# Projection weights multiplied by the conditional weights once per head group, raw tiles spread over the groups, and ten closing tiles in the last group

**Profile.** One profiled execution on the slowest core, in us unless ns is written; L12 is line 12 of the kernel. 1 busy time (PEld: TensorE's weight loads), 2 busy tenths in 40 slices (PEclk: granted clock), 3 DMA queues, 4 the chain that ended last, 5 costly groups with the idle time before them and its releaser, 6 DMA issues.

```text
span 2065.7 us, 29450 instructions
## 1 busy us (share of the span) xinstructions
PE 1750.4 (85%) x10703; PEld 894.4 (43%) x10703; DVE 1734.0 (84%) x1740; ACT 1706.9 (83%) x1842; POOL 1687.9 (82%) x722
## 2 busy tenths in 40 slices
PE   4678978899989898988898889889798888998766
PEld 4464534454445444543443444334344344443332
DVE  4348888898999889888898999899799998898757
ACT  0037899899999999889998999899898998898716
POOL 3027889888988999889988999899788998898756
PEclk9899999999999999998999999989999999999877
DMA  6421021221122213222232222222122112222165
GB/s 193 149 59 47 17 60 32 84 74 37 33 57 54 65 33 89 84 83 57 83 87 63 63 53 54 68 58 63 37 56 71 52 36 82 58 62 57 47 209 183
DMA packets 130956, 147.17 MB, mean 71 GB/s; under 512 B 27996, under 2 KB 78172, under 8 KB 130396
## 3 DMA queue, kind: packets, MB, share of 16 engines
q1 hardware_dynamic: 130812, 145.29, 24.6%
HBM read 54.28 MB, written 30.93 MB: 41 GB/s over the span
## 4 chain that ended last, share of the span: by engine, by line
PE 32%; ACT 25%; DVE 21%; issue 11%; POOL 6%; SPq 3%; DMA 2%; DVEq 0%; POOLq 0%; ACTq 0%
ACT yb L878 9%; DVE gb L1226 8%; DVE gb L1293 7%; ACT yb L880 7%; ACT gb L843 7%; PE sc L1067 6%; PE ov L1045 6%; PE dn L1045 5%; PE it L977 3%; POOL yb L799 3%; PE it L961 3%; SPq L535 3%; PE it L990 3%; PE it L957 2%; DVE stage L1151 1%
## 5 line engine op out<-in xcount | busy, mean ns | idle before, releaser
L799 POOL TENSOR_TENSOR yb<-yb 128x1024 f32<-128x1024 f32 x544 | 1494.3, 2758 | 295.5 <-DVE gb L1293 279.1
L1293 DVE TENSOR_TENSOR gb<-sc,yb 128x1024 f32<-128x1024 f32 x544 | 662.5, 1218 | 155.2 <-ACT yb L880 150.2
L1226 DVE TENSOR_TENSOR gb<-gb,yb 128x1024 f32<-128x1024 f32 x544 | 767.2, 1411 | 0.7 <-POOL yb L799 0.6
L878 ACT ACTIVATE yb<-sc 128x1024 f32<-128x1024 f32 x544 | 550.5, 1012 | 184.8 <-PE sc L1067 89.8
L1067 PE MATMUL sc<-qmv,kst 128*128 128x512 f32 (+3 forms) x1280 | 468.5, 449 | 179.4 <-DVE gb L1293 164.0
L880 ACT ACTIVATE yb<-yb 128x1024 f32<-128x1024 f32 x544 | 575.7, 1058 | 17.3
L843 ACT ACTIVATE gb<-gb 128x1024 f32<-128x1024 f32 x544 | 566.4, 1041 | 0.0
L1067 PEld LDWEIGHTS sc<-qmv,kst 128*128 128x128 f32 x1280 | 225.3, 199 | 488.8 <-DVE gb L1293 341.4
L1045 PE MATMUL ov<-gb,vv 128*32 128x512 f32 (+3 forms) x2560 | 322.2, 587 | 21.1 <-DVE den L1242 16.0
L1045 PE MATMUL dn<-gb,ones 128*32 128x512 f32 (+3 forms) x2560 | 307.5, 563 | 0.0
L957 PE MATMUL it<-hT,wT 128*128 128x512 f32 x496 | 238.2, 598 | 2.9 <-ACT area L855 1.2
(11 more groups left out here) (137 smaller groups left out, 1119.1 us busy)
## 6 DMA issues: line engine op xcount, KB each, us to landing
qmv<-stage SPq DMA_DIRECT2D x384, 64.0 KB
kst<-stage SPq DMA_DIRECT2D x384, 64.0 KB
area<-in_x_dram SPq DMA_DIRECT2D x58, 256.0 KB, 2.9
wT<-wT_d SPq DMA_DIRECT2D x7, 768.0 KB, 4.4
h_d<-area SPq DMA_DIRECT2D x16, 256.0 KB, 2.6
hT<-h_d SPq DMA_DIRECT2D x4, 1024.0 KB, 6.2
o_d<-oT SPq DMA_DIRECT2D x4, 1024.0 KB, 4.5
oT<-o_d SPq DMA_DIRECT2D x16, 256.0 KB, 3.3
```

Of the source, the lines that this page charges most:

```text
L799: pool.tensor_tensor(y, y, y, ALU.mult).then_inc(s_y2, 1)
L878: act.activation(yview(n), sc[:, n % SLOTS], ACT.Square).then_inc(s_s2, 1)
L1226: dve.tensor_tensor(gview(n), gview(n), yview(n), ALU.add).then_inc(s_num, 1)
L1293: dve.tensor_tensor(gview(n), sc[:, n % SLOTS], yview(n), ALU.mult).then_inc(s_g, 1)
```

**Starting point.**

| what | before |
|---|---|
| time, median of 3 | 2061.79 us |
| profiled execution | 2067.4 us, span 2065.7 us |
| TensorE busy | 1750.4 us (85%) |
| VectorE busy | 1734.0 us (84%) |
| ScalarE busy | 1706.9 us (83%) |
| GpSimd busy | 1687.9 us (82%) |
| the three activations of a pair, x544 each | mean 1012, 1058 and 1041 ns |
| GpSimd square of a pair, x544 | mean 2758 ns |
| matmuls for h (L977), x1024 | 133.8 us |
| DMA busy share, first three of 40 slices | 6, 4 and 2 tenths |

**Task.**

```python
h = x @ cond_W[id_b] + cond_b[id_b]
q, k, v = split(h @ w_qkv.T)                    # 16 heads of 32
s = q @ k.T / sqrt(32) - slope * abs(i - j)     # causal
p = 0.5 * (1 + s * rsqrt(1 + s * s))
x = x + ((p / (sum(p) + 1e-6)) @ v) @ w_out.T   # x1
a = x1 + relu(x1 @ W1[l] + b1[l]) @ W2[l] + b2[l]
z = layernorm(a) * gamma[l] + beta[l]
scale = max(abs(z)) / 127                       # one maximum over both batches
out = x1 + int8(round(z / scale)) @ w8.T * scale * w8_scale + bias
```

**Modification.** The weights of a head group are multiplied by the conditional weights (`fu`, three per batch and head group), and the projections then read x instead of h; `fb` makes the bias of q, k and v. The bias of q and k is added as they are staged; the bias of v is added to the output through the denominator. The setup does only what head group 0 of batch 0 needs: three weight tiles, eight tiles of x, the conditional weights, three products, q and k of the first chunk and q of the second. The other raw tiles of weights and x, turned, are items of the groups and come one by one through two buffers; products and batch 1's tiles of x are stored to DRAM and loaded when wanted. The first key has a staging tile of its own, and half of the first operands' transfers are issued from ScalarE's queue. The last group finishes ten tiles instead of twelve and leaves six behind it; in batch 1 the sums x1 are written straight to their place in oT instead of by a transfer. The loads of the end and the split of the bias additions between VectorE and GpSimd follow from that.

```diff
-def cond_jobs(j, start=0, end=0):
-
-    xt = Job(("xt", j), [0.45], (), start, end)
-    return [xt, Job(("h", j), [0.86] * 4, (xt,), start, end)]
+def raw_jobs(what, tiles, start, end):
+
+    return [Job((what, j), [0.45], (), start, end + n) for n, j in enumerate(tiles)]
+
+
+def spaced(jobs):
+
+    for early, job in zip(jobs, jobs[2:]):
+        job.after += (early,)
+        job.lag = SPACED
+    return jobs
+
+
+def fused_jobs(b, hg, raws, start, end):
+
+    fb = Job(("fb", 4 * b + hg), [0.3], tuple(raws), start, end)
+    return [fb] + [Job(("fu", 3 * (4 * b + hg) + s), [0.86] * 4, tuple(raws[s:s + 1]) + (fb,), start, end + 2 * s) for s in range(3)]
...
-        wanted = [(("q", 1), 0, 0), (("k", 1), 0, 8), (("v", 1), 0, 13)] if opens else []
+        wanted = [(("v", 0), 0, 3), (("k", 1), 0, 8), (("v", 1), 0, 13)] if opens else []
...
-    opening = Group(NC, [job for j in range(TT, KB)
-                         for job in cond_jobs(j, first[j // TT - 1], first[j // TT] - (12 if j >= 2 * TT else 5))], True, True, 1.5)
-
-    def made_early(tiles, until):
-
-        return [job for j in tiles for job in cond_jobs(j, 4, until)]
-
-    spare_a = Group(NC, made_early(range(0, 6), PAIRS - 4), True, slack=0.5)
-    spare_b = Group(NC, made_early(range(6, 12), PAIRS - 4), True, slack=0.5)
-    closing = Group(NC, made_early(range(12, KB), first[3] - 1), True, slack=0.5)
+    later = raw_jobs("wt", range(3, 6), 2, 16)
+    opening = Group(NC, [spaced(raw_jobs("xt", range(2 * TT, 3 * TT), 1, 9) + later + raw_jobs("xt", range(3 * TT, KB), 10, 24) +
+                                raw_jobs("wo", range(KC), 42, 64)), fused_jobs(0, 1, later, 8, 32)], True, True, 0.7)
+
+    raw2, raw3 = raw_jobs("wt", range(6, 9), 1, 14), raw_jobs("wt", range(9, 12), 1, 40)
+    fused2, fused3 = fused_jobs(0, 2, raw2, 1, 30), fused_jobs(0, 3, raw3, 1, 60)
+    raws = spaced(raw2 + raw3 + raw_jobs("xt", range(0, 5), 1, 62))
+    for job in raw3:
+        job.after += (fused2[0], fused2[1 + job.name[1] % 3])
+    spare_a = Group(NC, [raws, fused2 + fused3], True, slack=0.4)
+
+    turned = raw_jobs("ct", range(KC), 1, 14)
+    fused4, fused5 = fused_jobs(1, 0, turned, 1, 40), fused_jobs(1, 1, [], 1, 60)
+    eights = [job for n in range(KC) for c8 in [Job(("c8", n), [], (), 6 + 13 * n, 64)]
+              for job in (c8, Job(("w8", n), [0.45], (c8,), 4, 64))]
+    spare_b = Group(NC, [spaced(turned + raw_jobs("xt", range(5, 11), 1, 58)), fused4 + fused5, eights], True, slack=0.5)
+    closing = Group(NC, [spaced(raw_jobs("xt", range(11, KB), 1, 22)), fused_jobs(1, 2, [], 1, 40) + fused_jobs(1, 3, [], 1, 60)], True, slack=0.4)
...
-    DONE = KB - TT
-    APART = DONE - 2
-    ending = Group(NC, [job for j in range(DONE) for job in
-                        after_jobs(j, first[j // TT + 1] + LAG + NORM, first[NC] - 9 + j - KB + TT, first[NC] - 1, 1, 2)], False, slack=1.0, tight=True,
-                   apart=range(APART, DONE))
+    DONE = KB - TT - 2
+    ending = Group(NC, [[job for j in range(i, DONE, 2) for job in
+                         after_jobs(j, first[j // TT + 1] + LAG + NORM, first[NC] - 9 + j - KB + TT, first[NC] - 1, 1, 2)]
+                        for i in range(2)], False, slack=1.0, tight=True)
...
-    SETUP = 3 * KC + 2 * KC
-    PRO = SETUP + 2 * TT + 3
+    class Setup:
+        items = number([Job((what, j), []) for what, js in (("wt", range(3)), ("xt", range(TT)), ("ct", range(KC)), ("fb", [0]),
+                                                            ("fu", [0, 1]), ("q", [0]), ("k", [0]), ("xl", range(TT, 2 * TT)),
+                                                            ("q", [1]), ("fu", [2])) for j in js])
+        ranks, evacs = ranks(items, RAW)
+
+        @classmethod
+        def rank(cls, *name):
+            return cls.ranks[[job.name for job in cls.items].index(name)][1]
+
+    PRO = len(Setup.items)
...
-        wc, xin, xT = views(KC * C, 2 * C, KC * 2 * P)
+        wcT, xin, wst, hst, bst = views(KC * C, 2 * C, 3 * C, 2 * C, 8)
...
+        stage_k = yb[:, 2, :].bitcast(F32R).rearrange("p (t n) -> p t n", t=2)
+        als = gb[:, :, :].rearrange("p (r a) n -> p r (a n)", r=4)
...
+        def operand_heads(eng, which, c, heads, staged, done):
+
+            dst = operand_rows(which, c)
+            for h in heads:
+                for group, part in ((1, 0), (2, which), (3, 1 - which)):
+                    eng.dma_start(dst[group * D:(group + 1) * D, h, :], staged[h * D:(h + 1) * D, part, :].bitcast(F32)).then_inc(done, 16)
+
...
+            def load_raw(r):
+                what, j, b = raw_list[r]
+                source = (x_t[b, j] if what == "xt" else wo_t[j] if what == "wo" else
+                          cond_w[bass.ds(cids[b], 1)].rearrange("a (k p) m -> k p (a m)", p=P)[j] if what == "ct" else
+                          wq_t[:, j % 3, j // 3])
+                sp.dma_start(xin[:, r % 2], source).then_inc(s_x[r % 2], 16)
+
...
+            def load_fused(G, s):
+                b, hg = G // NG, G % NG
+                h = fused_at[3 * G + s]
+                sp.wait_ge(s_hst[h % 2], 16 * (h // 2 + 1))
+                sp.dma_start(wT[:, s], wf_d[b, hg, :, s]).then_inc(s_wt[s], 16)
+                if s == 0:
+                    sp.wait_ge(s_bst, 16 * G)
+                    sp.dma_start(bfs[:, G % 2, :], bf_d[b, hg]).then_inc(s_bfl, 16)
...
+            sp.dma_start(wq_raw, wq_t[:, :, 0]).then_inc(s_raw[0], 16)
+            sp.dma_start(x_raw[0], x_t[0, 0:TT].rearrange("j p d -> p j d")).then_inc(s_raw[1], 16)
...
-            cond_weights(0, cids[0])
-            sp.dma_start(wqkv_raw, wq_t).then_inc(s_raw[0], 16)
-            sp.dma_start(w8_raw, w8.bitcast(I32).rearrange("(m p) c -> p m c", p=P)).then_inc(s_raw[2], 16)
-            sp.dma_start(woT_raw, w_out.rearrange("(m p) c -> p m c", p=P)).then_inc(s_raw[1], 16)
-
+            sp.dma_start(wc_raw, cond_w[bass.ds(cids[0], 1)].rearrange("a (k p) m -> p (a k) m", p=P)).then_inc(s_raw[2], 16)
+            cond_bias(0)
+            sp.dma_start(x_raw[1], x_t[0, TT:2 * TT].rearrange("j p d -> p j d")).then_inc(s_raw[3], 16)
             sp.wait_ge(s_chain, 5)
-            sp.dma_start(qal, kst[0:NH, :, :].bitcast(F32)).then_inc(s_al, 16)
+            sp.dma_start(qal, als[0:NH].bitcast(F32)).then_inc(s_al, 16)
             sp.wait_ge(s_chain, 9)
-            sp.dma_start(kal, kst[32:32 + NH, :, :].bitcast(F32)).then_inc(s_al, 16)
-            for i, job in enumerate(PRO_JOBS):
-                if job.name[0] == "xt":
-                    sp.wait_ge(s_item, i + 1)
-                    load_x(0, job.name[1] + 2)
-
-            sp.wait_ge(s_evac, 2 * TT + 3 * KC)
-            sp.dma_start(wT_d.rearrange("g p s k n -> p g s k n"), wqT_s).then_inc(s_wst, 16)
-            sp.dma_start(wT[:, :, :, :], wqT_s[:, 0]).then_inc(s_wt, 16)
+            sp.dma_start(kal, als[32:32 + NH].bitcast(F32)).then_inc(s_al, 16)
+            sp.wait_ge(s_evac, Setup.rank("q", 0))
+            operand_heads(sp, 0, 0, range(HG // 2), stage, s_op)
             sp.wait_ge(s_al, 32)
             sp.wait_ge(s_zero, 2)
-            sp.wait_ge(s_evac, 2 * TT + 3 * KC + 1)
-            operand(0, 0, 0)
-            sp.wait_ge(s_evac, PRO)
-            operand(1, 0, 0)
-            sp.dma_start(woT_d, woT_s).then_inc(s_wst, 16)
-            sp.dma_start(w8T_d, w8T_s).then_inc(s_wst, 16)
+            operand_bias(0, 0, 0, s_op)
+            operand_bias(1, 0, 0, s_opk)
+            sp.wait_ge(s_evac, Setup.rank("k", 0))
+            operand_heads(sp, 1, 0, range(HG // 2), stage_k, s_opk)
+            for r in range(2):
+                load_raw(r)
+            sp.wait_ge(s_evac, Setup.rank("q", 1))
+            operand(0, 1, 0)
+            for s in range(3):
+                sp.wait_ge(s_evac_act, Setup.rank("wt", s))
+                sp.dma_start(wT_d[0, :, s], wst[:, s]).then_inc(s_wst[s], 16)
...
-                    if b == B - 1:
-                        sp.dma_start(oT[:, :, tok], res[a].rearrange("p (k n) -> p k n", k=KC)).then_inc(s_xst[a], 16)
-                    else:
+                    if b == 0:
...
+                    if b == B - 1:
+                        pool.tensor_tensor(res[a].rearrange("p (k n) -> p k n", k=KC), oT[:, :, j * P:(j + 1) * P],
+                                           b2row.rearrange("p (k n) -> p k n", k=KC), ALU.add).then_inc(s_b2[a], 1)
+                    else:
+                        pool.wait_ge(s_xst[a], 16 * (m + 1))
+                        pool.tensor_tensor(res[a], res[a], b2row, ALU.add).then_inc(s_b2[a], 1)
...
+            for i, job in enumerate(Setup.items):
+                if Setup.ranks[i][0] == "act":
+                    what, j = job.name
+                    tok = slice(j * P, (j + 1) * P)
+                    dst = wst[:, j] if what == "wt" else (hT if what == "xt" else wcT)[:, :, tok]
+                    act.wait_ge(s_item, i + 1)
```

(58 more changed lines are left out.)

**Effect.** Faster: a run takes 3.8% less time than it did.

The kernel after took 1986.38 us, the median of four runs (1984.94 to 1986.87), beside 2062.75 us for the kernel before on the same chip: ratio 0.962, 95% interval 0.9598 to 0.9643. Its profiled execution has a span of 1984.9 us, 80.8 us less than the 2065.7 us of before. The profiled execution of before, 2067.4 us, lies above its median, so the medians differ by less, 76.4 us.

What follows compares the result with a forecast made beforehand. The prediction took ScalarE to set the pace through the middle, at 3.08 us a pair, with two slow stretches at the start. Its terms summed as 2062 - 37 - 36 + 7 - 5 = 1991 us, 8 times in 10 between 1970 and 2018.

Steps and rivals of the forecast that it cites:

- The start: Before the first pair: less setup work before the first operands puts the first score near 53 us, 37 us less.
- The opening group: Second stretch: twelve transposes and a weight product or two replace twelve conditioned tiles; 10 us lost instead of 46, 36 less.
- The next groups: Next three groups: more evictions and four int8 copies, with VectorE and TensorE idle only a tenth, add 7 us.
- The last group and the end: Two tiles fewer save 6 us of ScalarE; six end tiles cost 10, minus a 7.4 us transfer: 5 us less together.
- The rival: Dependences in SyncE's queue block operand transfers, holding groups 0 to 3 back over 20 us each: about 2075 us; slower 0.04.

Runs made afterwards that it cites:

- a light setup: Kernel before with only group 0's three weight tiles loaded and turned, output and int8 weights left out, their stores ahead of the query; ratio 0.9961.

**Why the prediction was right in size, and where its steps missed.**

The kernel became 76.4 us faster, 1986.38 us against 1991 us predicted. The main cause is that the attention begins and runs up earlier: the nineteenth of 544 pairs begins at 104.2 us instead of 198.0 us, and 13.0 us of these 93.8 are given back behind it. Work that was taken away (the other weights and conditioned activations for batch 0), with the stores of weights moved behind the first operands, accounts for 43.5 us: so changed, the kernel before began its nineteenth pair at 154.5 us. The feed (separate key staging, two queues for the first operands, second query in the setup, loads of the second chunk) accounts for 28.7 us: with it put back, the kernel after began that pair at 132.9 us. The 21.6 us between these two kernels were not isolated. In the first of them TensorE stood idle for 17.9 us until 24.5 us, because loads of x were issued only at 17.5 us, where the kernel after has one load for all four tiles, issued at 2.3 us. Its chain also shows waits of 9.3, 2.7, 2.8 and 2.8 us for tiles of x behind stores and one another, where the kernel after has one of 4.3 us. That the order of the inputs and the stores are the remainder was read and not tested.

- **The start, predicted 37 us shorter.** It was 44.8 us shorter. The order of the work was as laid out, and that the second query and third product would stand ahead of the first scores held too. The term was mis-sized from the inputs on, which were allowed 10 to 16 us: TensorE began on the first turned tile at 6.5 us and was done with them at 15.2 us instead of 21, with the bias and two products at 27 instead of 32, and ScalarE took up the first scores at 46.5 us instead of 53. One row was misread without changing the sum: 64 matmul instructions in 9.0 us were taken for the four conditioned tiles of the old setup and are two of them, at 32 instructions a tile.
- **The opening group, predicted 36 us shorter.** It was 44.8 us shorter, but the step that put all of it on the twelve conditioned tiles failed. With these alone left out of the kernel before, the group took 243.6 us against 267.6, so they were 24 us. The second query was the next part: made in the group instead of the setup, it raised the group of the kernel after from 222.8 to 241.2 us. Every later query and key goes through one staging tile and 13 transfers of which most take 0.6 us to issue, so the operands of a chunk are a chain of their own.
- **The next groups, predicted 7 us longer.** The three groups took 19.4 us more, and with the rest of the opening group and the three after them 28.3 us. The step that failed is that the added work would for the most part find room in a tenth of idle time. In the third group VectorE's busy time rose from 193.1 to 208.8 us and TensorE's from 192.3 to 204.2 us, and ScalarE waited 22.0 us for scores and room instead of 11.8. Four casts were priced at 0.7 us each and took 1.59 us, since each stood until GpSimd's square was over. Leaving out the int8 items took the group from 225.3 to 217.6 us; three other variants that keep them took 221.9 to 224.0 us, so they cost 4 to 8 us. In the second group TensorE rose from 193.0 to 204.3 us, half of it the bias: 48 matmul instructions with one column each cost 5.8 us, which the prediction left out there. What that cost in time was not tried.
- **The last group and the end, predicted 5 us shorter together.** They were 15.3 us shorter: 12.4 us in the group and 2.9 us behind the last pair. The group was priced by ScalarE's share of the two tiles, 6 us, and that size failed. From about the twenty-ninth pair from the end to the last (window, length, busy of PE, PEld, DVE, ACT, POOL, clock, DMA share, GB/s), with ScalarE's first activation in the same window, before:

```profile
1838.00:1960.00 122.00, 99.57 (x541) 47.90 (x544) 97.88 (x108) 101.19 (x135) 100.21 (x60) 0.94 0.17 49
...
L878 ACT ACTIVATE yb<-sc 128x1024 f32<-128x1024 f32 x29 | 29.6, 1021 | 19.2 <-PE sc L1067 15.3 <-PE sc L1070 3.7
```

and after:

```profile
1775.50:1881.70 106.20, 86.22 (x493) 39.63 (x496) 91.28 (x97) 95.51 (x121) 94.34 (x52) 0.95 0.12 36
...
L989 ACT ACTIVATE yb<-sc 128x1024 f32<-128x1024 f32 x28 | 28.6, 1020 | 9.8 <-PE sc L1196 8.4 <-PE sc L1199 1.4
```

TensorE's work fell by 13.4 us, ScalarE's by 5.7 us, and ScalarE's wait for the scores from 19.2 to 9.8 us. That points at TensorE's share of the tiles, but the schedule of the closing steps in that group was changed as well, and neither was tried alone. The 2.9 us of the end are not shown to be a gain: five kernels with the old end took 102.0 to 106.0 us behind the last pair, and five with the new one 103.1 to 103.2 us. The old end was longest, 106.0 us, in the trace of before, where TensorE's granted clock was 0.77, and 102.0 us where it was 0.84; the new end has two tiles more and ran at 0.91. The 7.4 us transfer of the sums is gone from its chain.

Misses of +7.8 and +8.8 us in the start and opening group, +10.3 us in the last group and the end, and -17.2 us in the groups between partly cancel, so that the time came closer than its terms is in part luck. The rival, that the deeper dependence of loads and stores in the one queue would hold each of four groups back by over 20 us, did not come: the largest loss was 11.1 us, in the third group.

**What to carry to other kernels.**

When a pipeline fills slowly, take the work in front of it and its feed as two separate bounds: taking work away from this one moved the wait from the stores to the query's transfers, then to the next tiles of x, and a light setup alone was worth 0.4%. Order a queue by when its data are wanted and give the first two operands a staging tile each. Work spread into stretches whose engines are 90% busy isn't free; price each item by its own rows, small products above all, and an operation on VectorE by what GpSimd does beside it.

**What the runs showed of the hardware.**

- Issuing a transfer of 64 KB takes SyncE's queue about 0.6 us (twelve in 7.47 us), and six each on two queues were issued in 4.1 and 3.8 us side by side. The DMA page of the Trainium skill ("DMA: Bandwidth & Descriptors", section "Issuing engines are not separate DMA queues") says that issuing from several engines saves only the time of issuing, usually small beside the DMA. Here it wasn't small: the issues were 18.5 of the 22.8 us between the first operand's issue and the last one's.
- Right behind about 5 MB of stores and loads, issues take longer: the twelve transfers of the query took 11.9 us there, the first five 1.3 to 1.9 us each, and 7.6 us with the stores behind them.
- A VectorE operation that begins during a GpSimd square can end with it: four casts of 128x512 elements took 1.41 to 1.91 us and each ended 0.28 to 0.29 us after the square, where one of 128x2048 elements took 1.22 us with GpSimd idle.
- The end ran longer at a lower granted clock of TensorE: from the last pair on, the old end took 106.0 us at 0.77 of full speed, 103.8 us at 0.80, 102.5 us at 0.82 and 102.0 us at 0.84, in five traces. The new end took 103.1 us at 0.91, with 75.2 us of TensorE's work instead of 68.6 us.
